# Second attention: transposed scores in nine full banks a head, values weighed in two groups of key tiles

### What is the reference?

```python
def _L1_attn_ref(x, Wk, Wv, Wq, Wp, bp):
    k = x @ Wk
    v = x @ Wv
    q = jnp.einsum('btc,qcd->bqtd', x, Wq)
    wei = jnp.einsum('bqtd,bsd->bqts', q, k) * c ** (-0.5)
    wei = jnp.where(causal, wei, -jnp.inf)
    wei = jax.nn.softmax(wei, axis=-1)
    out = jnp.einsum('bqts,bsd->btqd', wei, v)
    return out.reshape(b, t, -1) @ Wp + bp

x = _layernorm(x + _L0_attn_ref(x, ...))
x = _layernorm(x + _L0_ffn_ref(x, ...))      # 8 experts, the best 2 of each token
x = _layernorm(x + _L1_attn_ref(x, ...))
x = _layernorm(x + _L1_ffn_ref(x, ...))      # ternary weights
```

### What does the change do?

The transposed scores of a head, 36 blocks of 128 keys by 128 queries, are laid end to end in nine full banks of 512 columns, key tile after key tile. For this the query tiles stand in another order, 0 3 4 7 and 6 5 2 1, so that the blocks of each key tile are one unbroken stretch. ScalarE makes nine exponentials of 512 columns a head into one of two buffers that hold a whole head. The weight tile of the values is cut from 128 to 64 columns, 32 of values and 32 of ones. For each key tile one matmul weighs the first four places into output rows 0 to 63 and another the last four into rows 64 to 127 of the same bank: 15 matmuls a head, each two instructions in float32, in place of 12. They are issued in two groups, key tiles 0 to 2 at the end of the head and 3 to 7 within the next head.

The output bank is copied out with one ScalarE copy in place of four; DMAs move values and sums to their places. The sums are inverted in a compact form and spread over the rows through DRAM, where VectorE inverted all 32 copies. Both normalisations move from VectorE to ScalarE. The two buffers of score rows are handed on in one fixed order, and what stood between the sequences (transposes, keys, values, queries, output projection) is placed inside heads. The stacking DMAs go from GpSimd's queue to that of SyncE. The loop over the middle sequences is unrolled.

```diff
...
+    TILE = (0, 3, 4, 7, 6, 5, 2, 1)
+    PLACE = [TILE.index(i) for i in range(NT)]
+    begin = [sum(i < t for i in TILE[:PER]) for t in range(NT)]
+    end = [PER + sum(i >= t for i in TILE[PER:]) for t in range(NT)]
+    blocks = [(t, place) for t in range(NT) for place in range(begin[t], end[t])]
+    at = [blocks.index((t, begin[t])) for t in range(NT)]
+    NB = len(blocks) // PER
+    assert NB * PER == len(blocks)
+    OUT_PAIRS = (slice(0, 4, 3), slice(4, 8, 3), slice(5, 7), slice(1, 3))
+    PIECE = SEQ // len(OUT_PAIRS)
...
-        prob = [sb(f"prob{n}", [P, BANK]) for n in range(3)]
-        nmax = sb("nmax", [P, NT])
+        v1 = [sb(f"v1{n}", [P, NT, 2 * HD]) for n in range(2)]
+        prob = [sb(f"prob{n}", [P, NB * BANK]) for n in range(2)]
+        stage = [sb(f"stage{n}", [P, BANK]) for n in range(2)]
...
+            def max_in(n):
+                wait_alone(sp, nm_hi, PRIMED + n + 1)
+                sp.dma_start(q_rows[n % QB][3 * HD:3 * HD + 1, :].rearrange("o (t q) -> o t q", q=P).bitcast(F32),
+                             nmT_hi[:].bitcast(F32)).then_inc(nm_in[n % QB], 16)
+                wait_alone(sp, s_free, released(("max", n)))
+                sp.dma_start(q_rows[n % QB][3 * HD + 1:3 * HD + 2, :].rearrange("o (t q) -> o t q", q=P).bitcast(F32),
+                             nmT_lo[:].bitcast(F32)).then_inc(nm_in[n % QB], 16)
+            def unstage(n):
+                b, h = divmod(n, HEADS)
+                wait_alone(sp, o_used, PRIMED + n + 1)
+                if h % PER == 0 and n >= PER:
+                    wait_alone(sp, inverse_out, 16 * (n // PER))
+                rows = slice(h % PER * HD, (h % PER + 1) * HD)
+                for side in range(2):
+                    first = HEADS * 2 * (h % PER) + HEADS * side
+                    sp.dma_start(compact[first:first + HEADS, :],
+                                 stage[n % 2][HD * (2 * side + 1):HD * (2 * side + 1) + 1, :].rearrange(
+                                     "o (r c) -> o r c", r=HEADS)).then_inc(compact_in[n % 2], 16)
+                for side in range(2):
+                    sp.dma_start(att[b % 2][rows, h // PER, side * BANK:(side + 1) * BANK],
+                                 stage[n % 2][2 * HD * side:2 * HD * side + HD, :]).then_inc(att_in[n % 2], 16)
...
+            def spread(b, group):
+                m = 2 * b + group
+                pool.wait_ge(inverted, PRIMED + m + 1)
+                pool.dma_start(inverse_dram[m].rearrange("(p c) -> p c", c=P // 2), compact[:]).then_inc(inverse_out, 16)
+                pool.wait_ge(inverse_out, 16 * (m + 1))
+                for h in range(PER):
+                    pool.dma_start(inverse[h * HD:(h + 1) * HD, group, :],
+                                   inverse_dram[m:m + 1, h * SEQ:(h + 1) * SEQ].to_broadcast([HD, SEQ])
+                                   ).then_inc(inverse_in, 16)
...
+            def scores_bank(key):
+                n = SLOT[key]
+                assert n == taken[0], (key, n, taken[0])
+                taken[0] += 1
+                if n >= 2:
+                    pe.wait_ge(s_free, PRIMED + n - 1)
+                return S[n % 2]
...
+            def scores_T(n, m):
+                b = n // HEADS
+                chunk = NB * n + m
+                if m == 0:
+                    pe.wait_ge(nm_in[n % QB], PRIMED + 32 * (n // QB + 1))
+                if chunk >= 2:
+                    pe.wait_ge(ex, PRIMED + chunk - 1)
+                s = ST[chunk % 2]
+                four = blocks[PER * m:PER * (m + 1)]
+                for t in sorted({t for t, _ in four}):
+                    places = [place for other, place in four if other == t]
+                    c = four.index((t, places[0])) * P
+                    last = nc.tensor.matmul(s[:, c:c + len(places) * P], k_rows[b % 2][:, tile(t)],
+                                            q_rows[n % QB][:, places[0] * P:(places[-1] + 1) * P], start=True, stop=True)
+                    if PLACE[t] in places:
+                        c += (PLACE[t] - places[0]) * P
+                        last = nc.tensor.matmul(s[:, c:c + P], ident_bf[:], maskT_bf[:], start=False, stop=True,
+                                                skip_group_check=True)
                 last.then_inc(st_ps, 1)
...
-            def weigh(b, h, c):
-                n = HEADS * b + h
-                half, t = chunks[c]
-                if t == 0 and h == 0:
-                    pe.wait_ge(z_done, PRIMED + NT * b)
-                if t == 0 and h:
-                    pe.wait_ge(o_used, PRIMED + HALVES * (n - 1) + half + 1)
-                pe.wait_ge(ex, PRIMED + NCH * n + c + 1)
-                off = max(0, t - PER * half) * P
-                nc.tensor.matmul(O[half][:, off:], v1[:, t, :], prob[c % 3][:, off:], start=(t == 0), stop=True,
-                                 skip_group_check=(t > 0)).then_inc(pv_ps, 1)
+            def weigh(n, first, last):
+                b = n // HEADS
+                if first == 0:
+                    if n >= 2:
+                        pe.wait_ge(o_used, PRIMED + n - 1)
+                    pe.wait_ge(s_free, released(("values", b)))
+                upto = at[last + 1] if last + 1 < NT else len(blocks)
+                pe.wait_ge(ex, PRIMED + NB * n + -(-upto // PER))
+                for t in range(first, last + 1):
+                    a, c = begin[t] * P, at[t] * P
+                    width = BANK - a
+                    nc.tensor.matmul(O[n % 2][:2 * HD, a:], v1[b % 2][:, t, :], prob[n % 2][:, c:c + width],
+                                     start=(t == 0), stop=True, skip_group_check=(t > 0)).then_inc(pv_ps[0], 1)
+                    if end[t] > PER:
+                        c, width = c + width, (end[t] - PER) * P
+                        nc.tensor.matmul(O[n % 2][2 * HD:, :width], v1[b % 2][:, t, :], prob[n % 2][:, c:c + width],
+                                         start=(t == 0), stop=True, skip_group_check=(t > 0)).then_inc(pv_ps[1], 1)
...
+            for n in range(TOTAL):
+                b, h = divmod(n, HEADS)
+                scores_T(n, 0)
+                row(n + 1, 7)
+                scores_T(n, 1)
+                if n:
+                    weigh(n - 1, 3, 7)
+                scores_T(n, 2)
+                row(n + 1, 6)
+                if h == 0:
+                    queries(b, 1)
+                if b and h in (1, 2):
+                    project_out(b - 1, 2 * h - 2)
+                if h == 5 and b + 1 < batches:
+                    turned(b + 1, 0)
+                if h == 6 and b + 1 < batches:
+                    queries(b + 1, 0)
+                if h == 7 and b + 1 < batches:
+                    values(b + 1)
+                scores_T(n, 3)
+                row(n + 1, 5)
+                scores_T(n, 4)
+                row(n + 1, 4)
+                if b and h in (1, 2):
+                    project_out(b - 1, 2 * h - 1)
+                if h == 5 and b + 1 < batches:
+                    turned(b + 1, 1)
+                if h == 6 and b + 1 < batches:
+                    keys(b + 1)
+                scores_T(n, 5)
+                row(n + 1, 3)
+                row(n + 1, 2)
+                scores_T(n, 6)
+                row(n + 1, 1)
+                row(n + 1, 0)
+                scores_T(n, 7)
+                transpose_max(n + 1)
+                scores_T(n, 8)
+                weigh(n, 0, 2)
+            weigh(TOTAL - 1, 3, 7)
+            for p in range(len(OUT_PAIRS)):
+                project_out(batches - 1, p)
+            pe.wait_ge(miss_done, PRIMED + 1)
+            nc.tensor.matmul(ST[0][:1, :1], missed[:], ones[:], start=True, stop=True).then_inc(total_ps, 1)
...
+            def exponential(n, m):
+                act.wait_ge(st_ps, PRIMED + NB * n + m + 1)
+                if m == 0 and n >= 2:
+                    act.wait_ge(pv_ps[0], PRIMED + 8 * (n - 1))
+                    act.wait_ge(pv_ps[1], PRIMED + 7 * (n - 1))
+                nc.scalar.activation(prob[n % 2][:, m * BANK:(m + 1) * BANK], ST[(NB * n + m) % 2][:], ACT.Exp).then_inc(ex, 1)
+            def copy_out(n):
+                act.wait_ge(pv_ps[0], PRIMED + 8 * (n + 1))
+                act.wait_ge(pv_ps[1], PRIMED + 7 * (n + 1))
+                if n >= 2:
+                    act.wait_ge(att_in[n % 2], PRIMED + 32 * (n // 2))
+                    act.wait_ge(compact_in[n % 2], PRIMED + 32 * (n // 2))
+                nc.scalar.activation(stage[n % 2][:], O[n % 2][:], ACT.Copy).then_inc(o_used, 1)
...
+            def normalise_x2(b, t):
+                act.wait_ge(statA, PRIMED + b + 1)
+                nc.scalar.activation(x2[b % 2][:, t], x1[:, t], ACT.Identity, bias=minusA[:, t:t + 1],
+                                     scale=rstdA[:, t:t + 1]).then_inc(x2_done, 1)
...
+            def invert(b, group):
+                m = 2 * b + group
+                for n in range(2):
```

(179 more changed lines are left out.)

638 lines of the change are left out of this document (259 added, 379 removed).

### Where does the old version spend its time?

How to read it: one execution, slowest core, us unless ns; L and a number is a source line. 1 busy time by engine, 2 the same in 40 slices (tenths; PEclk the granted TensorE clock), 3 DMA queues, 4 the chain that set the end, 5 groups by cost and what they waited for, 6 DMA issues and landing times. The chain is left out here.

```text
span 2260.9 us, 32665 instructions
## 1 busy us (share of the span) xinstructions
PE 1931.5 (85%) x10598; PEld 1543.1 (68%) x10599; DVE 1276.3 (56%) x2884; ACT 711.2 (31%) x1302; POOL 427.3 (19%) x404
## 2 busy tenths in 40 slices
PE   5988718888888992997997998984999999999996
PEld 4877618888888992555555555543778788788785
DVE  2566526666666566577676677563355355355353
ACT  2332202222222321453552553544222122122121
POOL 0033342222222003412312302101011011011010
PEclk9989859999999996999998999996999999999998
DMA  4112232222222113212321311205200000000000
GB/s 149 57 68 81 69 114 94 74 75 74 74 77 77 40 43 120 76 44 62 88 60 37 95 32 41 73 7 173 74 19 10 10 19 10 9 19 10 10 10 11
DMA packets 75538, 129.13 MB, mean 57 GB/s; under 512 B 9265, under 2 KB 58673, under 8 KB 73777
## 3 DMA queue, kind: packets, MB, share of 16 engines
q1 hardware_dynamic: 51040, 70.76, 9.7%
q0 software_dynamic: 14336, 47.50, 7.1%
q10 hardware_dynamic: 10064, 9.70, 1.2%
HBM read 80.49 MB, written 34.60 MB: 51 GB/s over the span
## 5 line engine op out<-in xcount | busy, mean ns | idle before, releaser
L1591 PE MATMUL mO<-mprob,mv 128*128 128x512 f32 (+3 forms) x768 | 333.3, 523 | 4.5 <-ACT mprob L1718 4.3
L1718 ACT ACTIVATE mprob<-mST 128x512 f32<-128x512 f32 (+3 forms) x384 | 183.3, 490 | 302.7 <-PE mST L1576 214.2
L1248 ACT ACTIVATE eh<-epsH,ebias 128x256 f32<-128x256 f32 x288 | 136.8, 475 | 407.0 <-PE epsH L1212 352.7
L192 PE MATMUL fmm<-fha,fh 128*128 128x512 f32 x1024 | 244.6, 398 | 12.1 <-ACT fh L287 6.6
L1853 DVE TENSOR_REDUCE mnmax<-mS 128x1 f32<-128x128 f32 (+7 forms) x256 | 188.0, 756 | 108.2 <-PE mS L1554 107.7
L192 PE MATMUL fmm<-fhb,fh 128*128 128x512 f32 x1024 | 242.0, 396 | 1.7 <-ACT fh L287 1.7
L1573 PE MATMUL mST<-mq_rows,mk_rows 128*128 128x512 f32 (+3 forms) x384 | 239.9, 635 | 3.0 <-DMA mq_rows<-mnmT_lo 3.0
L192 PEld LDWEIGHTS fmm<-fha,fh 128*128 128x128 f32 x1024 | 192.2, 189 | 64.5 <-ACT fh L287 7.1
L192 PEld LDWEIGHTS fmm<-fhb,fh 128*128 128x128 f32 x1024 | 191.5, 188 | 48.3 <-ACT fh L287 2.2
L327 ACT ACTIVATE fg<-fmm,fscl 128x512 f32<-128x512 f32 x128 | 88.0, 688 | 385.2 <-PE fmm L192 385.2
L277 POOL TENSOR_TENSOR fha<-fg,fha 128x512 fp32r<-128x512 f32 x64 | 82.5, 1290 | 603.9 <-ACT fha L297 603.9
(11 more groups left out here) (277 smaller groups left out, 4092.9 us busy)
## 6 DMA issues: line engine op xcount, KB each, us to landing
first_expert<-expert_weights_dram POOLq DMA_DIRECT2D x8, 2048.0 KB, 8.0
mchecked<-ffn_weights_dram SPq DMA_DIRECT2D x32, 352.0 KB, 3.0
fstaged<-ffn_weights_dram SPq DMA_DIRECT2D x20, 512.0 KB, 3.9
ex<-slots_dram SPq DMA_DIRECT2D x37, 256.0 KB, 2.6
results_dram<-ey ACTq DMA_DIRECT2D x37, 256.0 KB, 2.1
mq_rows<-mq_hi POOLq DMA_DIRECT2D x64, 128.0 KB, 2.6
axs<-xT_dram SPq DMA_DIRECT2D x4, 1024.0 KB, 7.1
axin<-x_dram SPq DMA_DIRECT2D x4, 1024.0 KB, 6.2
```

Of the source, the lines that this page charges most:

```text
L192: last = nc.tensor.matmul(ps, w, rhs[q][:, k, :], start=(k == 0 and q == 0), stop=(k == K - 1 and q == parts - 1))
L1248: nc.scalar.activation(h[:, m % 4], psH[m % 4][:], ACT.Relu, bias=bias[:, b, m:m + 1]).then_inc(h_act, 1)
L1591: nc.tensor.matmul(O[half][:, off:], v1[:, t, :], prob[c % 3][:, off:], start=(t == 0), stop=True, skip_group_check=(t > 0)).then_inc(pv_p ...
L1718: nc.scalar.activation(prob[c % 3][:, off:], ST[c % 2][:, off:], ACT.Exp).then_inc(ex, 1)
```

### What were the times without the change?

| what | value |
|---|---|
| median of 3 runs (lowest to highest) | 2268.67 us (2264.17 to 2269.51) |
| the profiled execution, its own time | 2262.59 us |
| its span, first to last instruction | 2260.9 us |
| mean granted TensorE clock | 0.924 |
| busy: TensorE matmul / weight load / VectorE / ScalarE / GpSimd | 85% / 68% / 56% / 31% / 19% |

### What did the forecast say?

TensorE was taken to set the pace: 31 x 11.8 + 3 x 18 = 420 us instead of 580, 160 us less; perhaps 10 us of VectorE waits and some 10 us at the end gave 2130 us, range 2085 to 2215.

### Faster or slower?

The edit saved 2.5% of the run time.

The changed kernel takes 2211.82 us (2207.62 to 2212.56, 4 runs) against 2268.87 us: a ratio of 0.9749, 95% interval 0.9731 to 0.9767, 57 us less. It is faster, as forecast, but by less than half of the 139 us that were forecast.

The account below looks back on a forecast made before the run.

Parts of the forecast that it names:

- Side by side: Value matmuls in the second attention: two output halves of the array run at once, halving a head's weighing, 3.7 us less.
- The undisturbed head: One head of the second attention falls from 15.0 to some 11.3 us, plus 0.5 us of wait on the maximum.
- The work of a sequence: Three seams between sequences, some 38 us each, keep 18 us of TensorE work and lose their waits inside heads.
- The strict order of the row maxima: VectorE's row maxima release the score banks in a strict order, which costs some waits, perhaps 10 us.
- 330 of 420 us: VectorE's busy need in the second attention after losing 49 us of reciprocals and some normalising: close, but not the bound.
- The wait for the maximum: 0.5 us added a head, as the maximum's DMA has only the last bank and three key tiles to hide behind.
- The end: New path at the end, sums through DRAM, then normalise and project, adds some 10 us.

### Why the forecast held in its direction and failed in its size

The forecast was 2130 us, 139 us less; measured were 57 us less, near the slow end of the range of 2085 to 2215 us. Differences between runs below are uncertain by 5 to 7 us. What the runs show, point by point:

- **Side by side, right, but not by a whole half.** The forecast took it that the two halves of the array, each with 64 weight columns, would work at the same time. They do: the matmuls of a pair start 10 ns apart and a head's weighing takes 4.5 us instead of 7.4 us (the forecast said 3.7). With the matmuls of one half all issued ahead of those of the other, which gave back 2.0 us a head of this, the kernel took 2256.2 us against 2264.2 us for the kernel before on the same chip (ratio 0.9964, against 0.9749 for the change). So the side-by-side weighing is the main cause of the gain, some 49 of the 57 us at least. The rest of the rewriting brought about 8 us net at most.
- **The undisturbed head, right in direction, too short.** A head was to fall from 15.0 to 11.3 us, and to 11.8 us with 0.5 us of wait for the maximum. The fourth head of the second sequence, which holds nothing of a sequence's work on TensorE and does not wait for the maximum, took 12.36 us, and heads of the last sequence that do wait for it 13.15 us. Of the 1.1 us above 11.3 us the weighing is 0.8 us; and as that head fell to 11.5 us when VectorE took its maxima over the first 128 scores only, VectorE's row maxima hold it back too.
- **The work of a sequence, wrong, and the largest miss.** The step that failed is that the work between sequences would keep only its TensorE time, estimated at 18 us a sequence, and "lose their waits, since they now lie inside heads". In the second sequence it costs 136.8 - 8 x 12.36 = 38 us, of which 3 us are VectorE's statistics in the fifth head. Over the whole phase, the 31 heads from the first transposed maximum to the last took 1490.35 - 907.01 = 583.3 us before and 1422.55 - 911.3 = 511.3 us after. With undisturbed heads of 14.97 and 12.36 us that leaves 119 us before and 128 us after for all that the sequences add, where the forecast had 54 us. The shorter heads brought 81 us, more than the whole gain; taking the work into the heads brought none.
- **Where these waits come from.** The transposes, the queries and the keys each pass through one of two score banks that are handed on in a fixed order, from TensorE to ScalarE (1.02 us a copy) to VectorE (1.22 us) and back, and TensorE stands still at the score row that is to use the same bank next, 24.8 us in all. With ScalarE's and VectorE's copies of them made for 8 of 1024 columns in the later sequences, and TensorE's work unchanged, these waits fell to 3.9 us and the kernel became 31 us faster (ratio 0.9613). Part of that goes with TensorE's clock: the head with queries and keys was granted 0.87, and 1.00 once the waits were gone. Even then the second sequence took 125.4 us, 27 us above eight undisturbed heads of 12.35 us, so 18 us was too little without these waits too. The work moved into the heads did not lose its waits; it made the heads wait.
- **VectorE, about right in size, but not seen in its place.** The strict order of the row maxima was to cost "perhaps 10 us". With the maxima taken over the first 128 scores the kernel became 16 us faster (ratio 0.9679), and together with the short copies of the point above 47 us faster (ratio 0.9540), the sum of both: two different waits. The forecast compared VectorE's total with the total time, 330 of 420 us. But in the head where the statistics of the next sequence fall due VectorE is busy 14.0 of 15.2 us, and that head is as long with the matmuls of the two halves issued one after the other, 15.2 us: there the shorter weighing bought nothing.
- **The wait for the maximum, met in size by luck.** 0.5 us a head, some 16 us in all, were added, on the reason that too little of TensorE's work was left to hide the DMA behind; TensorE waits 13.9 us. The runs show another cause for most of it: in the heads of the last sequence the DMA stands 0.9 us behind seven others on SyncE's queue. With the three that stack the queries issued earlier, ahead of those that carry off sums and values, the wait fell to 2.8 us and those heads from 13.15 to 12.35 us. But the kernel did not get faster (ratio 0.9771, interval 0.9748 to 0.9793), since the inverse of the sums then came back late for the output projection: the heads that wait for it grew from between 18.2 and 18.6 us to between 20.4 and 22.7 us.
- **The end, right for its named part.** Sums through DRAM, normalising and projecting took 23.5 us after the last value matmul, 13.5 us before: the 10 us forecast. From the last value matmul to the end of the span the kernel became 14.9 us slower in all; the other 4.9 us were not in the sum. Of these the trace shows 4.1 us: VectorE's statistics of the output now follow the last projection as a block of 2.7 us, where before they alternated with it, and ScalarE's last normalisation takes 4.0 us where VectorE's took 2.7 us.

With the short copies, the short maxima and the changed queue order together the kernel took 2144 us (ratio 0.9459), 66 of the 82 us that separate the measured from the forecast time. So what kept the kernel from the forecast is in the main that TensorE waits in its own order: for banks in the hands of ScalarE and VectorE, for VectorE's row maxima, and for the maximum behind other DMAs. One caution: the omissions shorten the streams of ScalarE and VectorE as well as the hand-over and raise TensorE's clock, and how much of the 31 us each of these holds was not separated. In the kernel with all three changes an undisturbed head takes 11.5 us, below the forecast, and all that the sequences add is still 1358.34 - 912.78 - 31 x 11.5 = 89 us where the forecast had 54 us; what makes up this rest was not taken apart further.

### What carries over to other kernels?

When the engine that sets the pace gets faster, go through one period instruction by instruction and ask which wait it had been hiding; shares of busy time over the whole stretch (here a forecast of 330 of 420 us for VectorE) do not tell that one head in eight is full. Work moved from a gap into a busy loop takes its hand-overs with it: if it passes through the buffers that the loop uses in strict order, every pass through another engine can stop the loop. And a DMA that ends a chain should not stand behind others on the queue that issues it, but before they change places look at which transfer the moved ones will then travel beside, and who waits for that one.

### What did the runs show of the hardware?

- Matmuls of the two column halves of the array overlapped even when they were not issued in turn. With all of one half issued first, the other half began at 1112.13 us, ahead of the last matmuls of the first (1112.45 to 1113.10 us).
- A pair did not take half of the time in all: 36 blocks fell from 7.4 to 4.5 us, a factor of 1.6. The Trainium skill, TensorEngine Tiling (Array Packing), Theoretical Speedup, gives up to 2 for a dimension of at most 64; this trace stays below it, and the two groups are uneven, 10 blocks against 11 and 8 against 7.
- An issue on SyncE's queue took some 0.6 us of that queue, so seven of them held the eighth back until 1410.87 us.
- The four DMAs that bring the inverse back from DRAM landed 2.6 to 3.4 us after their issue, and 4.0 to 5.3 us with three stacking DMAs issued beside them.
- Waits of 1.3 and 2.6 us of TensorE in one head went with a granted clock of 0.87, and the step between key matmuls rose from 0.23 to 0.43 us; with the waits gone the clock of that head was 1.00.
